# First expert slot normalised from PSUM, 64-row products in pairs, and a new order at the ends of picks and routing

## The chip, the cores and the metric

The kernel runs on one core of a Trainium2 chip. The metric is the device time of one execution in microseconds. One core has TensorE (PE, with its weight loads shown apart as PEld), VectorE (DVE), ScalarE (ACT), GpSimd (POOL) and SyncE (SP), which issues most DMAs. Each engine works through its own list of instructions in order; they meet only at semaphores. All arithmetic of the main path is in float32.

## What is computed

A small vision tower on 4 images of 64 x 64 pixels: a three-level patch embedding along a Hilbert curve, one attention layer with a class token, and a mixture of 8 experts.

```python
h = tokens(x)                      # 4 x 256 x 192: three levels, fused by Wf
h = concat([cls_tok, h], axis=1)   # 4 x 257 x 192 = 1028 rows
h = h + attention(layernorm(h))    # 8 heads of 24
x = layernorm(h)
route = softmax(x @ router_w + router_b)           # 8 experts
max_prob, max_ind = max(route), argmax(route)
for e in range(8):
    xe = where(max_ind == e, x, 0)
    out += where(max_ind == e, silu(xe @ w1[e]) * (xe @ w2[e]) @ w3[e], 0)
h = h + out * max_prob
```

## The kernel before

The work runs in stages, each engine's part written out by hand in the order in which that engine executes it.

**Picks and tokens (to about 36 us).** GpSimd gathers pixels of the three levels with indirect DMAs. The last 20 columns of level 0 are not gathered but picked by TensorE: `pick_runs(j)`, j from 0 to 9, multiplies one-hot matrices with a table of runs (4 products of 192 columns, float32), and VectorE's `pick(j)` multiplies by a mask and sums. Between the picks TensorE's list has small groups: the class token's products (`class_pair`-like loop over `2 * G`, then `vcls_mm`), the level-2 embedding (`e2_mm`), its fusion (`f2_mm`), the products that end in `wvx_mm`, the turning of level 1's pixels (`turn_images`, which waits for `px1_by_image`), and the level-1 embedding. ScalarE waits for `wvx_mm`, makes four small copies, and only then copies level 1's pixels by image, which signals `px1_by_image`. After the last pick TensorE turns the second half of level 0 (waits for `pick_done`), runs one product of 512 columns whose result nobody reads (`keep_warm`), turns the first half (waits for `px0_by_image`) and starts the tokens.

**Attention (to about 108 us).** A plan by steps; the change does not touch it.

**Routing.** Rows are handled in groups b = 0 to 3 of 256 rows; the last group also has tile `CLS` with the 4 class rows. For each group: VectorE's `second_residual` (statistics), GpSimd's `row_deviations` (`pow`, L523), VectorE's `choose` (logits L1539, best expert), TensorE's `rank`, VectorE's `place_rows` (position of each row, L1563), `keep_probs`, `find_first` (a one-hot matrix of the rows among an expert's first 128), GpSimd's `send_rows` (L574, an indirect DMA that scatters rows to a table in memory), and TensorE's `first_rows`, which gathers slot 0's 128 rows in PSUM by products (`first_mm`).

**Expert slots.** Slot s is 128 rows of one expert; slots 0 to 7 are the first 128 rows of each expert, slots 8 and up take the rest in halves of 64 rows, with weights fetched for them. Two such slots run here. Slot 0's rows come from PSUM, slots 1 to 7 by SP's loads from the table, one behind another, once all rows are sent. For a slot: VectorE's `slot_norm` (L1678 and L1679) writes `xn3`; TensorE's `slot_turn` (L1018) transposes it; ScalarE copies it to `xt3`; TensorE's `slot_up` makes gate and value (192 input channels = one product of 128 rows and one of 64; the 64-row ones of gate and value stand in the two halves of the array; each is 512 columns, float32, so two passes); ScalarE's `slot_gate` (Silu, L1277); VectorE's `slot_hidden` (L1685); TensorE's `slot_turn_hidden` (L1070); ScalarE's copy to `hid_t`; TensorE's `slot_down`; ScalarE's `slot_result`; VectorE's `slot_rows` (L1693 and L1694); GpSimd's indirect DMA to the output (L633). TensorE's list in the steady part is: up(s), turn(s + 1), down(s - 1), turn hidden(s).

The profile shows a product under the line of the helper that issues it (`mm`, L650), and copies by ScalarE under L1115. `area`, `heads` and `w_sb` are large tensors that hold many pieces.

Of the kernel before, what the change touches and what calls it, by code (L numbers as in the profile page):

```python
# [32 lines left out]
B = 4  # L33
# [36 lines left out]
REST = C - P  # L70
assert B * S > E * P and 2 * REST == P
# [44 lines left out]
def build(nc, pix0, runs0, pix1, pix2, idx, idx_row, lwt, wft, bf, cls_tok, wqk, wv, wqt, wproj, wpt, rw, rb, wup, w3,  # L116
          consts, grids, interp2, out):
    with ExitStack() as ctx:
# [142 lines left out]
        xt3, at = carve(at, P, 2, P)  # L261
# [141 lines left out]
        def stage_landed(s):  # L403

            return 16 * 4 * ((s - E) // 2 + 1)

# [108 lines left out]
        def _(pool):  # L515
# [62 lines left out]
            def row_deviations(b):  # L578
                t, n = routed_tiles(b)
                pool.wait_ge(var2_ready, b + 1 if b + 1 < B else B + 1)  # L580
                inverse_deviation(rows[:, t:t + n, C + 1], vare[:, t:t + n], n, rstd2_ready)

            def send_rows(b):
                t, n = routed_tiles(b)

                pool.wait_ge(pos_ready, b + 1)
                pool.wait_ge(prob_ready, b + 1)
                pool.wait_ge(rstd2_ready, b + 1)
                pool.wait_ge(row_ids, 2)
                pool.wait_ge(rows_ready, b + 1 if b + 1 < B else B + 1)  # L590
                if b == 0:
                    pool.wait_ge(empty_out, 16 * (E + 1))
                for i in range(t, t + n):
# [26 lines left out]
            row_deviations(3)  # L620
            send_rows(2)
# [26 lines left out]
        def _(pe):  # L648
# [64 lines left out]
            for i in range(2 * G):  # L713
# [8 lines left out]
            pick_runs(4)  # L722
# [6 lines left out]
            pick_runs(5)  # L729
# [14 lines left out]
            pick_runs(6)  # L744
# [8 lines left out]
            pick_runs(7)  # L753
# [16 lines left out]
            keep_warm(1, bank[4][:, :])  # L770
# [160 lines left out]
            def first_rows(b):  # L931
# [4 lines left out]
                pe.wait_ge(rstd2_ready, b + 1)  # L936
# [70 lines left out]
            first_rows(2)  # L1007
            keep_warm(1, bank[4][:, :])
            rank(3, SPARE["rk", 3])
            keep_warm(1, bank[4][:, :])  # L1010
            first_rows(3)
            count(0, SPARE["cn", 0])
            keep_warm(1, bank[4][:, :])

            def slot_turn(s):
                pe.wait_ge(xn3_ready, s + 1)
                for t in range(2):
# [3 lines left out]
            def slot_up(s):  # L1021
# [4 lines left out]
                for i in range(2):  # L1026
                    rest = slice(i * REST, (i + 1) * REST)
                    mm(bank[i][:, :], xt3[rest, 1, :], wup_sb[rest, at + 2 * HID:at + 3 * HID], True, False)
                mm(bank[0][:, :], xt3[:, 0, :], wup_sb[:, at:at + HID], False, True).then_inc(up1_mm, 1)
                mm(bank[1][:, :], xt3[:, 0, :], wup_sb[:, at + HID:at + 2 * HID], False, True).then_inc(up2_mm, 1)  # L1030

            def more_up(s):
# [3 lines left out]
                for i in range(2):  # L1036
                    rest = slice(i * REST, (i + 1) * REST)
                    for j in range(2):
                        cols = slice(j * SEG, (j + 1) * SEG)
                        mm(bank[i][cols, :], xt3[rest, 1, cols], stage_up[rest, s % 2, j, 2 * HID:3 * HID], True, False)  # L1040
# [780 lines left out]
```

## Time and profile before

| | |
|---|---|
| runs, us | 183.39, 183.55, 185.72; median 183.55 |
| the profiled execution, us | 182.65, around a span of 180.5 |
| mean granted TensorE clock | 0.996 |
| busy: PE, PEld | 168.6 us (93%), 115.1 us (64%) |
| busy: DVE, ACT, POOL | 104.6 us (58%), 68.4 us (38%), 53.2 us (29%) |
| slots, from first norm to end | 121.3 to 180.5 us |

The profile lists groups of instructions with their start, the time that they took together and, in square brackets, how long the engine had been idle before and what ended that. A matmul's own time includes its way through the array, so several in a row start closer together than their times say; the distance between starts tells what a pass costs. A float32 product shows as two passes.

### The profile page before, as it was taken

The page shows a single profiled execution, that of the slowest core. Times are in us where ns is not written, and L with a number is a line of the kernel's source. Part 1 is how long each engine was busy: PE and PEld are TensorE (multiplying, and loading weights), DVE is VectorE, ACT ScalarE, POOL GpSimd, SP SyncE. Part 2 cuts the span into 40 slices and gives each one's busy share as a digit, 9 for nine tenths or more (in the row PEclk, how much of TensorE's full clock was granted, in tenths as well). Part 3 has the DMA queues.
Part 4 walks back from the last instruction along what each step waited for, and adds up shares of the span by engine and source line. Part 5 has one row for each costly group of instructions (what it writes and reads, how often), then busy time and mean ns, then how long its engine had stood idle before and what let it go on. Part 6 is the DMA issues. An engine that isn't in the chain of part 4 may idle for free. (4 is left out here: it accounts for less than half of the span.)

```text
span 180.5 us, 3525 instructions
## 1 busy us (share of the span) xinstructions
PE 168.6 (93%) x1212; PEld 115.1 (64%) x1212; DVE 104.6 (58%) x349; ACT 68.4 (38%) x188; POOL 53.2 (29%) x82
## 2 busy tenths in 40 slices
PE   7999999899879999999999899999989999999980
PEld 3989897687646866566666556653456666554460
DVE  6899535296575477656999896947333323332321
ACT  2140022326436646435355561452234433343420
POOL 6877777033120101001204223462011122032222
PEclk9999999999999999999999999999999999999998
DMA  5991000099999999999701001021122799500001
GB/s 175 252 259 22 5 7 4 21 302 267 246 250 265 209 255 419 403 412 407 279 1 48 0 4 44 2 70 45 48 65 53 243 366 365 189 28 26 21 7 31
DMA packets 17952, 27.60 MB, mean 153 GB/s; under 512 B 2236, under 2 KB 13998, under 8 KB 17931
## 3 DMA queue, kind: packets, MB, share of 16 engines
q1 hardware_dynamic: 16114, 24.58, 45.5%
q0 software_dynamic: 1632, 2.07, 4.2%
q10 hardware_dynamic: 184, 0.68, 1.1%
q8 instruction: 12, 0.20, 0.5%
q14 instruction: 10, 0.07, 0.1%
HBM read 18.40 MB, written 9.11 MB: 152 GB/s over the span
## 5 line engine op out<-in xcount | busy, mean ns | idle before, releaser
L1473 DVE TENSOR_REDUCE nmax<-psum 128x2 f32<-128x512 f32 x32 | 20.4, 683 | 8.4 <-PE psum L650 8.4
L650 PE MATMUL psum<-wup_sb,area 64*128 64x512 f32 (+1 forms) x64 | 24.3, 629 | 0.3
L517 POOL DMA_INDIRECT area<-pix,idx_sb x22 | 21.4, 975 | 7.1 <-issue 6.0
L633 POOL DMA_INDIRECT out<-area,y_row x10 | 9.9, 990 | 45.5 <-DVE area L1694 36.9
L1198 ACT ACTIVATE area<-psum 128x512 f32<-128x512 f32 x32 | 17.2, 598 | 15.6 <-PE psum L650 15.6
L650 PE MATMUL psum<-heads,wqk_sb 96*128 96x257 f32 (+1 forms) x80 | 19.5, 371 | 0.7 <-ACT heads L1115 0.5
L650 PE MATMUL psum<-heads 32*128 32x256 f32 x256 | 18.3, 399 | 1.6 <-DVE nmax L1473 1.5
L1115 ACT ACTIVATE area<-psum 128x256 f32<-128x256 f32 (+6 forms) x27 | 13.1, 488 | 14.7 <-PE psum L1018 6.7
L1685 DVE TENSOR_TENSOR area<-area,psum 128x512 f32<-128x512 f32 x10 | 6.9, 686 | 18.7 <-ACT area L1277 15.9
L650 PEld LDWEIGHTS psum<-heads,wqk_sb 96*128 96x128 f32 x80 | 12.9, 189 | 6.1 <-issue 4.0
L650 PE MATMUL psum<-w_sb,wup_sb 128*128 128x192 f32 x80 | 16.5, 356 | 0.0
L650 PEld LDWEIGHTS psum<-heads 32*128 32x128 f32 x256 | 11.8, 183 | 6.5 <-issue 5.6
L650 PEld LDWEIGHTS psum<-wup_sb,area 64*128 64x128 f32 (+1 forms) x64 | 7.9, 187 | 11.6 <-issue 10.4
L650 PEld LDWEIGHTS psum<-w_sb,wup_sb 128*128 128x128 f32 x80 | 14.1, 206 | 0.9 <-issue 0.9
L602 POOL TENSOR_TENSOR over<-nm_pad,tok_x 128x8 f32<-128x8 f32 x8 | 1.6, 204 | 37.7 <-DVE nm_pad L1487 37.7
L1277 ACT ACTIVATE area<-psum 128x512 f32<-128x512 f32 x10 | 6.0, 597 | 16.7 <-PE psum L650 16.7
L650 PE MATMUL psum<-w_sb,area 128*128 128x192 f32 x64 | 11.8, 328 | 0.5 <-ACT area L1115 0.5
L574 POOL DMA_INDIRECT routed_rows<-rows,pos_i x9 | 8.9, 989 | 9.0 <-DVE rows L1569 4.2
L650 PEld LDWEIGHTS psum<-w_sb,area 128*128 128x128 f32 x64 | 10.2, 190 | 0.7 <-ACT area L1115 0.7
L1349 DVE TENSOR_TENSOR w_sb<-psum,w_sb 128x384 f32<-128x384 f32 x10 | 5.5, 555 | 8.0 <-PE psum L650 8.0
L650 PE MATMUL psum<-heads,area 128*64 128x192 f32 (+2 forms) x64 | 9.0, 471 | 0.7 <-ACT area L1115 0.7
L1693 DVE TENSOR_SCALAR y_row<-area 128x1 int32<-128x1 f32 x10 | 1.5, 154 | 13.8 <-ACT o_bf L1115 13.8
(192 smaller groups left out, 280.9 us busy)
## 6 DMA issues: line engine op xcount, KB each, us to landing
routed_rows<-empty SPq DMA_DIRECT2D x8, 882.0 KB, 13.2
wup_sb<-wup SPq DMA_DIRECT2D x8, 768.0 KB, 16.0
w_sb<-w SPq DMA_DIRECT2D x8, 384.0 KB, 17.0
heads<-wup SPq DMA_DIRECT2D x4, 768.0 KB, 5.5
heads<-w SPq DMA_DIRECT2D x4, 384.0 KB, 7.2
area<-routed_rows SPq DMA_DIRECT2D x7, 98.0 KB, 1.9
k<-consts ACTq DMA_DIRECT2D x1, 654.5 KB, 4.3
wqk_sb<-wqk SPq DMA_DIRECT2D x1, 384.0 KB, 6.3
```

The source lines that it names most:

```text
L517: pool.indirect_dma_start(out=dst, out_offset=None, in_=src, in_offset=bass.IndirectOffsetOnAxis(ap=idx_sb[:, col:col + 1].bitcast(U32), a ...
L574: pool.indirect_dma_start(out=scratch, out_offset=bass.IndirectOffsetOnAxis(ap=pos_i[0:n, t:t + 1].bitcast(U32), axis=0), in_=rows[0:n, t, ...
L602: pool.tensor_tensor(over[:, r, :, :], nm_pad[:, r, :, DEN:P:HP], less, ALU.subtract).then_inc(over_ready, 1)
L633: pool.indirect_dma_start(out=out, out_offset=bass.IndirectOffsetOnAxis(ap=y_row[:, i:i + 1].bitcast(U32), axis=0), in_=y[:, i, :], in_off ...
L650: return pe.matmul(dst, lhs, rhs, start=first, stop=last)
L1115: return act.activation(dst, src, ACT.Copy)
L1198: act.activation(pt[:, h, :, 0:N], T_BANK[head][:, :].rearrange("p (j n) -> p j n", j=HALVES), ACT.Exp).then_inc(pt_ready, 1)
L1277: act.activation(gate[:, :], bank[0][:, :], ACT.Silu).then_inc(gate_ready, 1)
L1349: dve.tensor_tensor(picked, bank[PICK_BANK[j % len(PICK_BANK)]][:, 0:2 * RUN * B * V0] .rearrange("p (i c t) -> p i c t", i=2, t=RUN), pla ...
L1473: dve.tensor_reduce(nmax[:, head // HG % 2, :, head % HG], S_BANK[head][:, :].rearrange("p (i n) -> p i n", i=HALVES), AX_X, ALU.max, nega ...
L1685: dve.tensor_tensor(hid[:, :], gate[:, :], bank[1][:, :], ALU.mult).then_inc(hid_ready, 1)
L1693: dve.tensor_scalar(y_row[:, i:i + 1], xs[:, at + 3:at + 4], float(NO_ROW), None, ALU.add)
```

## The change

1. **Slot 0.** `slot_norm(0)` reads the gathered rows from PSUM (waits for `first_mm`) and no longer waits for ScalarE's copy to `xs`; ScalarE makes this copy after the norm, for the later residual.
2. **Slots 0 and 1.** TensorE turns slot 0's hidden values ahead of slot 1's up-products; ScalarE copies them ahead of slot 1's gate. A keep-warm product shrinks from 256 to 128 columns.
3. **Slots 2 to 7.** The 64-row products of an even slot and of the odd slot behind it stand together (`slot_rest(s)`, `slot_rest(s + 1)`), then come the 128-row ones of each slot in its turn (`slot_full`). Odd slots from 3 on use banks 5 and 6 (`up_banks`), `xt3` has two buffers, and norm, transposes and copy run two slots ahead instead of one.
4. **Routing.** The last inverse deviations are split in two; `choose(3)` comes before `find_first(2)`, `keep_probs(3)` before `place_rows(3)`; `first_rows(2)` moves behind `rank(3)`; keep-warm products there shrink; GpSimd waits for the positions last.
5. **Picks.** Each of picks 4 to 7 moves one group ahead on TensorE, pick 4 on VectorE ahead of the class values; the keep-warm product before the first half of level 0 is gone.

The core of the diff:

```diff
+            class_pair(0)
+            class_pair(1)
+
+            pick_runs(4)
+            class_pair(2)
+            class_pair(3)
...
-            pick_runs(6)
+            pick_runs(7)
             for t in range(2):
                 mm(small[0:B, 32:32 + E], xt1[:, t, :, N], rwc_sb[:, t, :], t == 0, t == 1)
...
-            pick_runs(7)
             pe.wait_ge(px1_by_image, 1)
...
             turn_images(bank[6], px0b[:, 1, :, :, :].rearrange("p b g v -> p b (g v)"), L0, px0_t)
-            keep_warm(1, bank[4][:, :])
...
             row_deviations(2)
             row_deviations(3)
+            row_deviations(4)
             send_rows(2)
...
             keep_warm(1, bank[4][:, :], 256)
-            first_rows(2)
             keep_warm(1, bank[4][:, :])
             rank(3, SPARE["rk", 3])
-            keep_warm(1, bank[4][:, :])
+            first_rows(2)
+            keep_warm(1, bank[4][:, :], 256)
             first_rows(3)
             count(0, SPARE["cn", 0])
-            keep_warm(1, bank[4][:, :])
+            keep_warm(1, bank[4][:, :], 384)
...
+        def up_banks(s):
+            return (bank[5], bank[6]) if PAIRED <= s < E and s % 2 else (bank[0], bank[1])
...
+            def slot_full(s):
+                at = s * 3 * HID
+                for i, up in ((0, up1_mm), (1, up2_mm)):
+                    mm(up_banks(s)[i][:, :], xt3[:, s % 2, 0, :], wup_sb[:, at + i * HID:at + (i + 1) * HID], False, True)\
+                        .then_inc(up, 1)
...
             slot_turn(0)
             keep_warm(1, bank[4][:, :], 256)
-            slot_up(0)
+            slot_rest(0)
+            slot_full(0)
             slot_turn(1)
-            keep_warm(1, bank[4][:, :], 256)
-            pe.wait_ge(hid_ready, 1)
-            slot_up(1)
+            keep_warm(1, bank[4][:, :], 128)
             slot_turn_hidden(0)
+            slot_rest(1)
+            slot_full(1)
             slot_turn(2)
             slot_down(0)
             slot_turn_hidden(1)
-            for s in range(2, E):
-                slot_up(s)
-                slot_turn(s + 1)
+            slot_turn(3)
+            for s in range(PAIRED, E):
+                if s % 2 == 0:
+                    slot_rest(s)
+                    slot_rest(s + 1)
+                slot_full(s)
+                if s + 2 <= E:
+                    slot_turn(s + 2)
                 slot_down(s - 1)
...
+            act.wait_ge(xn3_ready, 1)
             copy(xs[:, 0:ROW], FIRST_ROWS[:, 0:ROW]).then_inc(first_in, 1)
...
                 for i in range(n):
+                    if t + i == CLS:
+                        dve.wait_ge(rstd2_ready, B + 1)
                     last = dve.scalar_tensor_tensor(out=logits[:, i, :], in0=h2_x[:, t + i, :],
...
             keep_probs(2)
+            choose(3, None)
             find_first(2)
-            choose(3, None)
+            keep_probs(3)
             place_rows(3, SPARE["rk", 3])
-            keep_probs(3)
             find_first(3)
...
-                    dve.wait_ge(first_in, 1)
+                    dve.wait_ge(first_mm, 1)
```

TensorE's list in the middle of the picks, before. `rwc_sb,heads` and `k_cls,wqt_sb` are the group that ends in `wvx_mm`, `w_sb,wup_sb` is a pick, `k,area` is the turning of level 1's pixels:

```order
L650 MATMUL psum<-w_sb,wup_sb 128x192 [waits picked_ready,run_hot_ready]
L650 MATMUL psum<-w_sb,wup_sb 128x192 x3
L650 MATMUL psum<-rwc_sb,heads 4x8 x2
L650 MATMUL psum<-k_cls,wqt_sb 96x4 x4
L650 MATMUL psum<-w_sb,wup_sb 128x192 [waits picked_ready,run_hot_ready]
L650 MATMUL psum<-w_sb,wup_sb 128x192 x3
L679 MATMUL psum<-k,area 96x128 [waits px1_by_image]
```

The same place on TensorE in the changed kernel, from the fusion of level 2 (`bf_sb,k`) on:

```order
L658 MATMUL psum<-bf_sb,k 64x192
L658 MATMUL psum<-w_sb,wup_sb 128x192 [waits picked_ready,run_hot_ready]
L658 MATMUL psum<-w_sb,wup_sb 128x192 x3
L658 MATMUL psum<-rwc_sb,heads 4x8 x2
L658 MATMUL psum<-k_cls,wqt_sb 96x4 x4
L687 MATMUL psum<-k,area 96x128 [waits px1_by_image]
```

A pick that stood between the two groups now stands ahead of both. ScalarE's list at this place is the same before and after; here as before, with the copies that answer `wvx_mm` ahead of the one that turns the pixels by image:

```order
L1115 ACTIVATE wvx_sb<-psum 96x2x8 [waits attn_w_in,wvx_mm]
L1115 ACTIVATE wvx_sb<-rwc_sb 96x2x8
L1115 ACTIVATE wproj_sb<-psum 128x2x8
L1115 ACTIVATE tok_x<-psum 4x8
L1115 ACTIVATE area<-area 128x8x4x12 [waits px1_in]
```

Nothing moved there: the copy for level 1 still comes fifth.

TensorE's list for slots 1 and 2 before, from slot 1's up-products on. `wup_sb,area` 128x512 is an up-product, L1070 a hidden transpose, L1018 a slot's transpose, `w_sb,area` a down-product:

```order
L650 MATMUL psum<-wup_sb,area 128x512 [waits xt3_ev,w1_in,hid_ready]
L650 MATMUL psum<-wup_sb,area 128x512 x3
L1070 MATMUL psum<-k,area 128x128 [waits hid_ready]
L1070 MATMUL psum<-k,area 128x128 x3
L1018 MATMUL psum<-k,area 128x128 [waits xn3_ready]
L1018 MATMUL psum<-k,area 128x128
L650 MATMUL psum<-w_sb,area 128x192 [waits hid_t_ev]
```

And TensorE in the changed kernel, for slots 1 and the pair of 2 and 3:

```order
L1089 MATMUL psum<-k,area 128x128 [waits hid_ready]
L1089 MATMUL psum<-k,area 128x128 x3
L658 MATMUL psum<-wup_sb,area 128x512 [waits xt3_ev,w1_in]
L658 MATMUL psum<-wup_sb,area 128x512 x3
...
L1032 MATMUL psum<-k,area 128x128 [waits xt3_ev,xn3_ready]
L1032 MATMUL psum<-k,area 128x128
L658 MATMUL psum<-wup_sb,area 128x512 [waits xt3_ev,w2_in]
L658 MATMUL psum<-wup_sb,area 128x512
L658 MATMUL psum<-wup_sb,area 128x512 [waits xt3_ev,w3_in]
L658 MATMUL psum<-wup_sb,area 128x512 x3
```

The hidden transposes come first; in the pair, two 64-row products of slot 2, two of slot 3 (behind the wait for w3) and two of 128 rows of slot 2 follow each other.

VectorE at the end of routing in the changed kernel, where `find_first(2)` (`area<-pos_i,area` 128x256) stood before the first logits:

```order
L1604 RECIPROCAL rows<-prob_s 128x2 [waits pexp_ready]
L1574 SCALAR_TENSOR_TENSOR logits<-h_x,rows,rb_sb 128x8 [waits pexp_ready,rstd2_ready]
L1574 SCALAR_TENSOR_TENSOR logits<-h_x,rows,rb_sb 128x8
L1574 SCALAR_TENSOR_TENSOR logits<-h_x,rows,rb_sb 128x8 [waits rstd2_ready]
...
L1586 TENSOR_TENSOR chosen<-topi,k 128x24 [waits dve_done]
L1610 TENSOR_TENSOR area<-pos_i,area 128x256 [waits pos_ready]
L1604 RECIPROCAL rows<-prob_s 128x3 [waits pexp_ready]
L1594 TENSOR_TENSOR place<-psum,chosen 128x24 [waits rank_mm]
```

Only the third logit operation waits for the class rows' deviation.

## Rows read from the trace of the kernel before

**Rows 1.** The page, part 2: granted TensorE clock in 40 slices, in tenths
```profile
PEclk9999999999999999999999999999999999999998
```
**Rows 2.** A window of one slot: start:end, us, then busy PE, PEld, DVE, ACT, POOL, clock, DMA, GB/s
```profile
138.80:143.76 4.96, 4.96 (x24) 3.08 (x23) 1.68 (x5) 1.91 (x4) 0.99 (x1) 1.00 0.59 178
```
**Rows 3.** Timeline of TensorE in the picks: start, us, engine, line, what, count [idle before]
```profile
25.09 1.55 PE L650 MATMUL psum<-w_sb,wup_sb 128*128 128x192 f32 x8
26.47 0.60 PE L679 MATMUL psum<-k,area 128*96 128x128 f32 x4
...
32.12 0.62 PE L679 MATMUL psum<-k,xn_rows 128*48 128x128 f32 x4 [0.39 <-DVE xn_rows L1355]
32.58 1.02 PE L650 MATMUL psum<-k 128*128 128x512 f32 x2
33.44 0.60 PE L679 MATMUL psum<-k,xn_rows 128*48 128x128 f32 x4
```
**Rows 4.** Timeline of ScalarE at `wvx_mm`
```profile
25.27 0.18 ACT L1115 ACTIVATE wvx_sb<-psum 96x16 f32<-96x16 f32 x1 [2.16 <-PE psum L650]
...
25.57 0.53 ACT L1115 ACTIVATE area<-area 128x384 f32<-128x384 f32 x1
```
**Rows 5.** Timeline of VectorE: last pick, last pixels by image
```profile
31.52 0.55 DVE L1355 TENSOR_REDUCE xn_rows<-w_sb 128x24 f32<-128x384 f32 x1
...
32.54 0.18 DVE L1415 COPY xn_rows<-area 128x24 f32<-128x24 f32 x1 [0.33 <-DMA area<-pix,idx_sb]
```
**Rows 6.** Timeline of TensorE: the longest wait in attention
```profile
53.79 0.41 PE L650 MATMUL psum<-heads,q_cls 128*32 128x257 f32 x2 [1.07 <-DVE heads L1493]
```
**Rows 7.** Timelines of GpSimd and VectorE in the last group's routing
```profile
115.19 0.86 POOL L523 TENSOR_TENSOR rows<-vare,half_neg 128x3 f32<-128x3 f32 x1 [3.02 <-DVE vare L1529]
116.08 0.50 DVE L1539 SCALAR_TENSOR_TENSOR logits<-h_x,rows,rb_sb 128x8 f32<-128x8 f32 x3 [0.17 <-POOL rows L523]
118.59 0.18 DVE L1563 TENSOR_REDUCE pos_i<-place 128x3 int32<-128x24 f32 x1
119.63 0.96 POOL L574 DMA_INDIRECT routed_rows<-rows,pos_i  x1 [0.95 <-DVE pos_i L1563]
```
**Rows 8.** Timelines around slot 0; last, one line's instructions (min/median/max ns)
```profile
119.42 1.45 PE L650 MATMUL psum<-rows,area 128*128 128x196 f32 x6
121.28 0.38 DVE L1678 TENSOR_SCALAR area<-area 128x192 f32<-128x192 f32 x1 [1.92 <-ACT area L1115]
122.13 0.38 PE L1018 MATMUL psum<-k,area 128*128 128x128 f32 x2
L1435 DVE TENSOR_SCALAR xn_rows<-psum,mv,rstd x8: 469/472/476, 38.3 to 43.2; 128x192 f32<-128x192 f32 x8
```
**Rows 9.** Timelines of VectorE and TensorE, slots 1 to 3
```profile
126.00 0.38 DVE L1678 TENSOR_SCALAR area<-area 128x192 f32<-128x192 f32 x1 [0.81 <-DMA area<-routed_rows]
127.67 3.04 PE L650 MATMUL psum<-wup_sb,area 64*128 64x512 f32 x8
131.87 1.57 PE L650 MATMUL psum<-w_sb,area 128*128 128x192 f32 x8 [0.47 <-ACT area L1115]
138.23 0.63 PE L1070 MATMUL psum<-k,area 128*128 128x128 f32 x4
```
**Rows 10.** Timeline of weight loads in slot 2's up-products
```profile
133.83 0.30 PEld L650 LDWEIGHTS psum<-wup_sb,area 64*128 64x128 f32 x4
134.89 0.30 PEld L650 LDWEIGHTS psum<-wup_sb,area 128*128 128x128 f32 x2 [0.76 <-issue]
135.43 0.19 PEld L650 LDWEIGHTS psum<-wup_sb,area 128*128 128x128 f32 x1 [0.24 <-issue]
```
**Rows 11.** Output stores: one send of GpSimd, the rewrite of its buffer, landing times
```profile
150.19 0.98 POOL L633 DMA_INDIRECT out<-area,y_row  x1 [4.69 <-DVE area L1694]
158.72 0.41 DVE L1694 SCALAR_TENSOR_TENSOR area<-o_bf,area 128x192 f32<-128x192 bf16 x1
DMA to landing us min/median/max: 2.2/2.3/6.7
```

More of the change, by code:

```diff
@@ L578, in row_deviations @@
             def row_deviations(b):
-                t, n = routed_tiles(b)
-                pool.wait_ge(var2_ready, b + 1 if b + 1 < B else B + 1)
+                t, n, _ = tiles(b)
+                pool.wait_ge(var2_ready, b + 1)
                 inverse_deviation(rows[:, t:t + n, C + 1], vare[:, t:t + n], n, rstd2_ready)
@@ L584, in send_rows @@
                 t, n = routed_tiles(b)
-                pool.wait_ge(pos_ready, b + 1)
-                pool.wait_ge(prob_ready, b + 1)
-                pool.wait_ge(rstd2_ready, b + 1)
+                last = b if b + 1 < B else B
                 pool.wait_ge(row_ids, 2)
-                pool.wait_ge(rows_ready, b + 1 if b + 1 < B else B + 1)
+                pool.wait_ge(rows_ready, last + 1)
+                pool.wait_ge(rstd2_ready, last + 1)
                 if b == 0:
                     pool.wait_ge(empty_out, 16 * (E + 1))
+                pool.wait_ge(prob_ready, b + 1)
+                pool.wait_ge(pos_ready, b + 1)
                 for i in range(t, t + n):
@@ L712, in _, with class_pair @@
                 mm(bank[6][:, 0:G * P], xcp[:, t, :], wv_pad[:, t, :, :].rearrange("p h d -> p (h d)"), t == 0, t == 1)
-            for i in range(2 * G):
+            def class_pair(i):
                 for t in range(2):
@@ L935, in first_rows @@
                 pe.wait_ge(prob_ready, b + 1)
-                pe.wait_ge(rstd2_ready, b + 1)
+                pe.wait_ge(rstd2_ready, b + 1 if b + 1 < B else B + 1)
                 pe.wait_ge(rows_ready, b + 1 if b + 1 < B else B + 1)
@@ L1307, in _ @@
             slot_turned_hidden(1)
-            for s in range(2, E + 1):
-                slot_step(s)
+            slot_turned(3)
+            for s in range(PAIRED, E):
+                slot_gate(s)
+                if s + 2 <= E:
+                    slot_turned(s + 2)
+                slot_result(s - 1)
+                slot_turned_hidden(s)
+            slot_step(E)
             while_used(act, used_slots(act), E + 1, slot_step, slot_result)
@@ L1393, in _ @@
             spread_hot(4)
+            pick(4)
             dve.wait_ge(vcls_mm, 1)
@@ L1410, in _ @@
             last.then_inc(vcls_ev, 1)
-            for j in range(4, TURNS):
+            for j in range(5, TURNS):
                 pick(j)
@@ L1675, in slot_norm @@
                 after_slots(dve, xt3_t, s)
-                x, at = xs[:, s * ROW:s * ROW + C], s * ROW + C
-                mean, rstd = xs[:, at:at + 1], xs[:, at + 1:at + 2]
+                row = FIRST_ROWS[:, 0:ROW] if s == 0 else xs[:, s * ROW:(s + 1) * ROW]
+                x, mean, rstd = row[:, 0:C], row[:, C:C + 1], row[:, C + 1:C + 2]
                 dve.tensor_scalar(xn3[:, 0:C], x, mean, rstd, ALU.subtract, ALU.mult)
@@ L1709, in _ @@
             slot_hidden(1)
+            slot_norm(3)
             slot_rows(0)
-            for s in range(2, E + 1):
-                slot_step(s)
+            for s in range(PAIRED, E):
+                if s + 2 <= E:
+                    slot_norm(s + 2)
+                slot_hidden(s)
+                slot_rows(s - 1)
+            slot_step(E)
             while_used(dve, used_slots(dve), E + 1, slot_step, slot_rows)
```

29 lines of the change are left out of this document (16 added, 13 removed).

## Prediction

> **What bounds the kernel now.** I read the page first. The TensorE clock line stays at full rate until the last slice [rows 1], so what follows is counted at the full clock. I then cut the end of the run, where the ten slots of the expert layer run one after another, into windows from one up-product to the next. TensorE is busy for 4.96 of 4.96 us in a window, VectorE for 1.68, ScalarE for 1.91 [rows 2]: a slot lasts as long as TensorE's own list. The same holds in the pick stage, where TensorE's groups follow each other without a hole up to the wait at 32.12 [rows 3]. So I walked TensorE's list in three places, and wherever it waits I asked which engine answers last. The chain of waits on the page was of no use, since it follows GpSimd's own queue.
>
> **Part 1, picks (a loss of about 0.3 us).** The pick products, two class pairs and the reordering on VectorE are the same work in another order, so they cost nothing where TensorE has no hole. One move does open a hole. Before, the group that ends in `wvx_mm` stands ahead of pick 7. ScalarE answers it with four small copies from 25.27 and then turns the level-1 pixels by image, 25.57 to 26.10 [rows 4], all under pick 7 (25.09 to 26.47). TensorE's transposes at 26.47 find them ready [rows 3]. Now pick 7 stands ahead of that group and the transposes directly behind it. The group ends near 26.47, ScalarE takes its 0.18 us reaction plus 0.30 plus 0.53, the pixels are ready at 27.5, and with 0.05 to 0.1 us from a result to TensorE (VectorE's 32.07 to TensorE's 32.12 in [rows 3, 5]) the transposes start at 27.6 instead of 26.47: 1.1 us later. Nothing between there and the last pick can absorb it. The last pick's sum, 31.52 to 32.07 [rows 5], moves to 32.64 to 33.19, and the transposes that wait for it from 32.12 to 33.24.
>
> Against this, the 512-column keep-warm product at 32.58 goes [rows 3]. It held the last transposes back until 33.44, although their pixels were in order at 32.72 (32.54 plus 0.18) [rows 5]. Now they follow the first four directly: 33.24 plus the 0.46 that lies between 32.12 and 32.58 gives 33.70. That is 0.26 later than 33.44, and with the extra hand-over I take 0.3. The bounds: if ScalarE's block were hidden, the transposes could start near 32.85, a gain of 0.55; if every boundary cost 0.1 more, a loss of 0.5. I stay near the loss, because the queue order on ScalarE is fixed and its times are all measured. Attention behind it is the same work and moves as a block.
>
> **Part 2, routing (a gain of about 0.45 us to the first slot, 0.6 us to the sent rows).** The last inverse deviations are one GpSimd operation of 3 columns, 115.19 to 116.05, and VectorE's logits start at 116.08 right behind [rows 7]. Split, the first two columns can start at 114.6 (their variance is ready when VectorE has finished the 128-row tile) and the last column ends at about 115.95. Two of three logit operations then run before it, and the third ends at 116.1 instead of 116.58: 0.45 us. The move of `find_first(2)` behind `choose(3)` is needed for that, and fills time in which VectorE waited for the ranks. The ranks need no longer wait for a row product and a second keep-warm product. Positions (ready 118.77, [rows 7]) and the first-slot products (start 119.42, [rows 8]) both come 0.45 earlier. The send of these rows started 0.86 after the positions, since it also needs the probabilities, which VectorE wrote after them. In the new order the positions are last, so another 0.1 goes: the sends, and the loads of slots 1 to 7 behind them, move by 0.55 to 0.6 us. GpSimd's own spacing of 1.27 between sends stays.
>
> **Part 3, the first two slots (1.5 us with part 2's share inside).** The norm of slot 0 took ScalarE's copy first (0.33) and began at 121.28. It will read PSUM at 120.5. A 192-column operation of this kind costs 0.472 from PSUM and 0.375 from SBUF [rows 8], so it gives back 0.1 to 0.15 and ends at 121.2. The Trainium skill (VectorE: DVE Perf Modes, "The TRN2 errata") charges a PSUM source 120 cycles against 58 and no doubled rate, an estimate of 0.17 us here; with that figure in place of the row the sum would be the same. That is because TensorE is then held by its keep-warm product of 384 columns, which ends near 121.47. The slot's transposes start there instead of at 122.13: 0.66 earlier, and the up-product likewise.
>
> Next, slot 1's rows decide: their norm began at 126.00, when they landed [rows 9], and goes to 125.4. Slot 0's hidden values follow at 125.9 and are done at 126.6. TensorE used to start slot 1's up-products at 127.67, then turned slot 0's hidden values, and stood idle 0.47 before slot 0's down-product at 131.87, since ScalarE had still to copy them [rows 9]. With the turn first (126.7 to 127.2) slot 1's up-products start at 127.3, end at 130.2, and the down-product finds its input copied. From there: slot 2's transposes 0.21, down-product 1.3, slot 1's hidden transposes 0.45, slot 3's transposes 0.21, so the products of slot 2 start at 132.6 instead of 133.83 [rows 10]. That is 1.25, and slot 3's transposes, 0.21, are already done, which gives 1.46. Slot 3's 64-row products must wait for ScalarE's two copies behind slot 1's hidden transposes; I find them ready at 133.5, when slot 2's 64-row products end: a stall of 0 to 0.1. Sum of the part: 1.4.
>
> **Part 4, the 64-row products in pairs (a gain of 1.26 us).** In a slot, the 64-row weight loads come at 133.83 and the first full-height load at 134.89, behind a gap of 0.76 [rows 10]. In between run two rounds of 512 columns. A round costs 0.43, as the later full-height passes show (a load of 0.19 and a gap of 0.24 each); two are 0.86, so 0.20 is lost. The first full-height pass takes 0.54 (134.89 to 135.43), 0.11 too much. At the entry, four transposes from 138.23 at 0.11 each end at 138.67 and the next products start at 138.80, where the window begins [rows 9, 2], 0.11 too much again. So a change between the two heights and back costs about 0.42, and 4.96 less this is what the passes themselves add up to. Slots 2 to 7 changed six times; in pairs they change three times: 3 x 0.42 = 1.26. Bounds: 0 if the loss came with each slot's products and not with the change, 1.26 if all goes. The Trainium skill (TensorEngine Tiling (Array Packing), "Key Properties") says that a change of tiling mode drains TensorE, which is the upper end; the row's 0.76 gap agrees. Slots 8 and 9 keep their order. The other engines have over 2 us of free time per slot [rows 2], and loads two slots ahead are early: slots 1 to 7 come in one after another in the time of a few slots, and the norm of slot 1 is the last one that a load held back [rows 9].
>
> **Sum.** 0.3 - 1.4 - 1.26 = about -2.4 us (part 2 is counted in part 3: all that it does reaches the end through the first slots). The profiled execution took 182.65 around its span of 180.5; the changed one would take 180.3. The median of the three runs is 183.55, 0.9 above the profiled one, so I forecast **181.2 us**.
>
> **Rivals.**
> *A, the hole in the picks is hidden* (0.1): ScalarE's copies turn out short or the pixels' last gather decides. For it: the gather landed only at 32.5. Against it: the answer chain of 1.1 us is longer than what is free. Gain 3.2, 180.4 us.
> *B, pairing saves nothing or half* (0.15): the loss is tied to 64-row loads and not to the change of height. For it: 0.1 of the 0.42 is a weight load that shows in any order. Against it: the gap of 0.76 stands before the full-height load, while the four 64-row loads come together [rows 10]. Gain 1.1 to 1.8, 181.8 to 182.5 us.
> *C, the clock falls* (0.05), the case on the other side: TensorE now pauses for 1.1 us at 26.5 and loses a keep-warm product at 32.6. If the granted clock went to its lower level, the work between 27.6 and 33.2, 5.0 us of it, would take up to twice as long. At 5.0 us lost, less the 2.4 won, the time is 186.2 against 183.55, slower by 1.4%; it decides as soon as more than 2.4 us of work runs at the lower level. Against it: a wait of 1.07 us at 53.79 left the clock at full [rows 6, 1].
> *D, the stores* (0.05): the output of slot 3 was sent at 150.19 while expert weights were streaming and took up to 6.7 us to land [rows 11]. VectorE may not write that buffer again before it has landed. The rewrite came at 158.7 [rows 11] and comes at about 157.5 (slot 6's pair, started 151.9, and 5.6 us behind it); the stream of weights moves by only 0.3, so I expect the landing at 156.6 and 0.9 us of slack. If it is used up, up to 1 us is lost: 182.2 us.
> *The forecast itself* has 0.65.
>
> **How the numbers follow.** The forecast's own uncertainty is 0.2 us for part 1, 0.3 for part 3, 0.2 for part 4 and 0.4 for the median. Case A reaches down to 180.1 and case B up to 182.6, so the range is 180.0 to 182.8. Two per cent, about what a measurement of this kernel can tell from no change, is 179.9 on the lower side: only case A together with everything else going well reaches it, 0.08. Slower by over 2% (187.2) needs case C and more: 0.02. Within 2%: 0.90.
>
> **What would show it.** Part 1: in the changed profile, ScalarE's by-image copy starts near 27.0, TensorE shows an idle of 1 us before the transposes behind it, and the second group of 48-row transposes starts at 33.7, not before 33.4. Part 2: a single-column GpSimd operation near 115.9 (plus part 1's 0.3) and the first load of slot rows 0.6 after its relative place before, no later. Part 3: TensorE has no hole at slot 0's down-product; slot 2 starts 1.25 earlier relative to attention's end. Part 4: in slots 2 to 7, two slots in 9.5 us instead of 9.93, and one gap of about 0.76 per pair. Wrong would be: a token stage that starts earlier than before, pairs that last 9.9, or a granted clock below full between 26 and 36.

## The result, and the profile after

| | before | changed |
|---|---|---|
| median, us | 183.49 (20 executions) | 182.91 (20 executions) |
| from the lowest to the highest | 183.07 to 185.91 | 180.58 to 184.06 |
| the profiled execution, its span | 182.65, 180.5 | 182.31, 180.4 |

The ratio is 0.9946, 95% interval 0.9925 to 0.9966: 0.3 to 0.8% faster, within 2%. Executions over 1.5% above the fastest of the same kernel are left out of the ratios and of the medians in the experiments (the changed kernel has 182.77 without them), but not of this table. The forecast was 181.2, with a range of 180.0 to 182.8. The sign is right, the median lies just above the range, and three quarters of the forecast gain are missing. Yet in the profiles the compute ends 1.96 us earlier. I go through the profile in the order of the prediction and end where it stopped looking.

**Picks.** TensorE in the changed kernel, in the columns of [rows 3]:

```profile
26.10 0.87 PE L658 MATMUL psum<-k_cls,wqt_sb 128*96 128x4 f32 x8
27.91 0.64 PE L687 MATMUL psum<-k,area 128*96 128x128 f32 x4 [0.93 <-ACT area L1140]
...
33.60 1.06 PE L687 MATMUL psum<-k,xn_rows 128*48 128x128 f32 x8 [0.39 <-DVE xn_rows L1387]
```

and ScalarE, whose copies hold it up, as in [rows 4]:

```profile
27.01 0.18 ACT L1140 ACTIVATE wvx_sb<-psum 96x16 f32<-96x16 f32 x1 [2.16 <-PE psum L658]
...
27.32 0.54 ACT L1140 ACTIVATE area<-area 128x384 f32<-128x384 f32 x1
```

The hole is there, named by its releaser: 0.93 us of idle TensorE until ScalarE has written level 1's pixels by image. But the last transposes start at 33.60, 0.36 later than the forecast 33.24. That is not the hole. The first 16 passes of 192 columns (8 products) take longer, before any reordered work; one row of TensorE from the kernel before and one from the changed kernel:

```profile
5.66 4.22 PE L650 MATMUL psum<-w_sb,wup_sb 128*128 128x192 f32 x16
```

```profile
5.69 4.64 PE L658 MATMUL psum<-w_sb,wup_sb 128*128 128x192 f32 x16
```

Same work, 4.22 against 4.64. In the trace such passes first start 0.32 apart and from some moment on 0.16 apart. That moment was about 8.4 here and 9.3 there, and at just these moments the trace's record of the granted clock begins, with 1.00 (8.43 and 9.31). The windows by stretch print 1.00 before it too, but the passes there go at half the pace, as they would at the lower of the clock's two levels. The moment differs between executions (the 16 took from 4.22 to 5.46 in the profiles of this study), so I measure what follows from the last variance of attention on (VectorE's last BATCH_NORM_STATS2), not from zero: 114.39 before, 114.99 changed.

**Routing.** GpSimd in the changed kernel, columns as in [rows 7]:

```profile
115.16 1.20 POOL L529 TENSOR_TENSOR rows<-vare,half_neg 128x2 f32<-128x2 f32 x2 [2.40 <-DVE vare L1562]
117.10 1.03 POOL L580 DMA_INDIRECT routed_rows<-rows,pos_i  x1 [0.74 <-POOL rows L529]
118.43 0.97 POOL L580 DMA_INDIRECT routed_rows<-rows,pos_i  x1 [0.30 <-issue]
...
122.23 0.91 POOL L580 DMA_INDIRECT routed_rows<-rows,pos_i  x1 [0.31 <-issue]
```

and VectorE:

```profile
114.99 0.35 DVE L1554 BATCH_NORM_STATS2 stat<-psum 4x6 f32<-4x192 f32 x1
...
116.11 0.51 DVE L1574 SCALAR_TENSOR_TENSOR logits<-h_x,rows,rb_sb 128x8 f32<-128x8 f32 x3
...
118.50 0.18 DVE L1598 TENSOR_REDUCE pos_i<-place 128x3 int32<-128x24 f32 x1
```

The logits stand at 116.11 and the positions at 118.50, where they were at 116.08 and 118.59 in an execution that was 0.6 ahead: gains of 0.57 and 0.69. The five sends now follow one another without a wait for positions; the last starts 7.24 after the variance instead of 7.77 (122.16 minus 114.39). That is 0.53.

**First slots.** VectorE and then TensorE, which answer to [rows 8, 9]:

```profile
120.83 0.49 DVE L1713 TENSOR_SCALAR area<-psum 128x192 f32<-128x192 f32 x1 [1.55 <-PE psum L658]
...
126.12 0.38 DVE L1713 TENSOR_SCALAR area<-area 128x192 f32<-128x192 f32 x1 [1.24 <-DMA area<-routed_rows]
```

```profile
127.37 0.75 PE L1089 MATMUL psum<-k,area 128*128 128x128 f32 x4
128.05 3.04 PE L658 MATMUL psum<-wup_sb,area 64*128 64x512 f32 x8
130.93 0.38 PE L1032 MATMUL psum<-k,area 128*128 128x128 f32 x2
131.15 1.47 PE L658 MATMUL psum<-w_sb,area 128*128 128x192 f32 x8
```

The down-product of slot 0 at 131.15 has no idle in front of it, where there had been 0.47. Slot 2's products start at 133.24: 18.25 after the variance, before 19.44 (133.83 minus 114.39).

**Pairs.** Weight loads in the first pair, as in [rows 10], and windows of the three pairs and of the way to slot 8, as in [rows 2]:

```profile
134.11 0.33 PEld L658 LDWEIGHTS psum<-wup_sb,area 64*128 64x128 f32 x4 [0.57 <-issue]
135.20 0.30 PEld L658 LDWEIGHTS psum<-wup_sb,area 128*128 128x128 f32 x2 [0.76 <-issue]
```

```profile
133.24:142.81 9.57, 9.57 (x45) 6.11 (x44) 3.15 (x9) 3.97 (x9) 2.04 (x2) 1.00 0.28 73
142.81:152.34 9.53, 9.53 (x45) 6.17 (x44) 3.36 (x10) 3.82 (x8) 1.97 (x2) 1.00 1.01 366
152.34:161.65 9.31, 9.31 (x43) 6.00 (x42) 2.85 (x8) 3.43 (x7) 1.97 (x2) 1.00 0.43 160
```

The gap of 0.76 ahead of the full-height load comes once per pair, and pairs last 9.5. The Trainium skill (TensorEngine Tiling (Array Packing), "Key Properties") has TensorE drain when its tiling mode changes; the trace agrees, with this gap of 0.76. From slot 2 to slot 8 it is 28.41 us. Before, it was 29.78 (163.61 minus 133.83). Of these 1.37, 0.21 are slot 3's transposes, which now stand ahead of slot 2, so 1.16 are left for the pairs.

**The end.** GpSimd's last store in the changed kernel, and all DMA traffic from 175 to 182 us (GB/s in 40 slices of 0.175 us, the queues' packets, and the issue with its us to landing):

```profile
175.51 0.98 POOL L641 DMA_INDIRECT out<-area,y_row  x1 [1.91 <-DVE area L1731]
```

```profile
GB/s 0 0 9 0 0 0 47 0 0 0 0 142 177 49 0 0 0 0 0 26 0 0 9 0 0 0 0 0 0 0 0 0 0 0 0 0 0 0 0 0
...
q8 instruction: 1, 0.02, 1.2%
...
out<-area,y_row POOLq DMA_INDIRECT x1, 4.0
```

The same in the kernel before, from 176 to 182 us (slices of 0.15; slot 8's store is still arriving in the first four):

```profile
177.47 0.98 POOL L633 DMA_INDIRECT out<-area,y_row  x1 [1.91 <-DVE area L1694]
```

```profile
GB/s 21 278 62 10 0 0 0 0 0 0 31 0 55 10 0 0 0 0 0 0 242 92 26 0 0 109 0 0 0 0 0 0 0 0 0 0 0 0 0 0
...
out<-area,y_row POOLq DMA_INDIRECT x1, 2.3
```

Here is the missing time. The last store is issued 1.96 earlier, but takes 4.0 us to land instead of 2.3. The burst at 176.9 to 177.4 is the store; behind it comes a single late packet at 178.4. Of the store's 16 parts, 15 had landed by 177.77 and the last at 179.55. The queue named "instruction", by which engines read their program, has one transfer of 16 KB in that stretch, from 177.10 to 178.46. Slot 8's store had a late part as well, in both kernels (before: 15 parts by 177.53, one at 178.73; changed: 174.93 and 176.10), but nobody waited for it. What is new is that the last store has one.

### The profile page after: what moved, and what is told of

Same layout as the page of the kernel before. It is cut to its first block and busy times, and to the rows that moved or that the text cites. A ratio compares the mean times of both kernels' runs of the same rounds, so it can differ in the third digit from the quotient of the medians.

```text
span 180.4 us, 3534 instructions
## 1 busy us (share of the span) xinstructions
PE 165.9 (92%) x1210; PEld 115.5 (64%) x1210; DVE 104.6 (58%) x349; ACT 68.2 (38%) x188; POOL 53.4 (30%) x83
## 5 line engine op out<-in xcount | busy, mean ns | idle before, releaser
L658 PE MATMUL psum<-wup_sb,area 64*128 64x512 f32 (+1 forms) x64 | 23.5, 616 | 0.1
L658 PE MATMUL psum<-area,heads 128*32 128x257 f32 x128 | 9.0, 386 | 0.0
```

Of the source, the lines that this page charges most:

```text
L658: return pe.matmul(dst, lhs, rhs, start=first, stop=last)
```

## Experiments

What stood open was whether the compute gain is real in most executions, and what the late part of the last store waits for. The name "late part" is used below for a 16th part that lands over 1 us behind the other 15. The runs were measured in four series, each with the kernel before beside it (183.4 in the first, 183.6 to 183.8 in the others), so differences of medians across series are good to a few tenths at best.

### 1. No code for unused slots, in both kernels

The kernel is built for up to 16 slots. Each engine's code for slots 10 to 15 stands nested in branches, and ten slots are used.

```diff
         def while_used(eng, used, s, step, finish):
 
-            if s == SLOTS:
+            if s == E + 2:
                 finish(s - 1)
```

after_short:

> The changed kernel with the nested code for slots 10 to 15 left out (this input uses ten slots, so nothing that runs is left out, only the code that the program jumps over at its end). Theory T (the end is one late piece of the last store, behind a read of code that the jump asks for): the last store is issued as before at about 175.5 and lands whole in about 2.3 us instead of 4.04, so the time falls by about 1.8, to 180.3 to 181.2. Rival C (the store's landing of 4 us is the store's own, e.g. two stores 5.8 us apart, or the output's addresses): landing still about 4 us, time 182.4 to 183.2. Rival V (executions outside the profile compute longer than the profiled one): also 182.4 to 183.2, but with a landing of 2.3 in the profile.

before_short:

> The kernel before with the same code for slots 10 to 15 left out. Theory T: in the kernel before the late piece was that of slot 8's store (landed 178.7, ahead of the end), so nothing is to be had: 183.0 to 183.7, last store issued at about 177.5, landing 2.3. The difference to after_short is then the gain of the compute, 2.0 to 2.4. Rival C and V: 183.0 to 183.7 too, but less than 1 us above after_short.

Measured: after_short 180.68 (180.18 to 181.34), ratio to before 0.9862 (0.9839 to 0.9886); before_short 183.16, ratio 0.9983 (0.9967 to 0.9999). The last store of after_short (issued 175.76), from 175 to 182 us:

```profile
GB/s 0 0 0 0 0 0 0 0 0 0 0 0 0 234 75 0 0 0 0 0 0 0 0 0 0 0 0 0 0 0 0 0 0 0 0 0 0 0 0 0
...
out<-area,y_row POOLq DMA_INDIRECT x1, 2.3
```

One burst, no late packet, no instruction transfer. Leaving code out takes 2.1 us from the changed kernel and 0.2 to 0.3 from the one before. The difference between the two, 2.5 us by the medians and 2.2 by the ratios, is what the change does to the compute. Theory T stands; C and V fall.

### 2. A later store

```diff
                 pool.wait_ge(y_ready, s + 1)
+                if s == E + 1:
+                    for _ in range(2):
+                        pool.memset(nm_pad[:, :, :, :], 0.0)
+                        pool.drain()
```

after_late_store:

> The changed kernel with two memsets of 0.53 us each on GpSimd between the last y being ready and the last store, whose values nobody reads: the last store is issued 1.1 to 1.3 later, at about 176.7. Theory T: the late piece waits for a read of code that ends at a fixed time (about 179), so that the end moves by much less than the delay: 182.7 to 183.3, landing 2.3 to 3.2. Rival C: all of the delay is seen, 184.0 to 184.3, landing 4.0. Rival V: 184.0 to 184.3 too.

The same on after_short:

> after_short with the two memsets ahead of the last store that cost 2.0 in the profile of after_late_store (last store 7.75 instead of 5.77 after VectorE's last product of gated values) and 0.6 in its time. Theory T (without the reads of code nothing but the store's own landing stands behind it): all of it is seen, 182.5 to 182.9. Rival V (something else at a fixed time closes the program): less than 1.2 of it, 180.7 to 181.9.

Measured: 183.54 (182.50 to 184.22) and 182.56 (182.10 to 183.19). GpSimd in after_late_store:

```profile
176.51 0.52 POOL L643 MEMSET nm_pad<- 128x512 f32 x1 [1.69 <-DVE area L1735]
177.36 0.52 POOL L643 MEMSET nm_pad<- 128x512 f32 x1 [0.33 <-issue]
178.70 0.98 POOL L645 DMA_INDIRECT out<-area,y_row  x1 [0.81 <-issue]
```

The delay is 2.0 rather than the 1.1 to 1.3 I had expected (178.70 is 7.75 behind VectorE's last product of gated values, in the changed kernel it is 5.77), since each drain costs time too. Without the unused code 1.88 of it is seen in the median; with it only 0.8, which is above the range that I had given for the shorter delay. So the store of the changed kernel could be 2 us later at a cost of under 1: its issue alone does not set the end. Its landing in this profile was 2.3, as T needs.

### 3. Whose code

The same cut for TensorE alone, and for the other four alone (a parameter `end` of `while_used`, `E + 2` instead of `SLOTS`).

> The changed kernel with the code for slots 10 to 15 left out of TensorE's program alone (none of it runs with this input). In the profile of the changed kernel TensorE's branch over that code takes 3.5, at 172.9, and two reads of 16 KB on the instruction queue stand around it. Theory T1 (it is the reading of TensorE's code that delays a piece of the last store): no branch of 3.5, the instruction queue two reads of 16 KB shorter, landing 2.3, time 180.4 to 181.0 as after_short. Theory T2 (another engine's reads): 182.4 to 183.2, landing near 4.

> The changed kernel with that code left out of the programs of the other four engines and kept in TensorE's. T1: TensorE's branch of 3.5 stays and with it the late piece, 182.4 to 183.2. T2: 180.4 to 181.0.

Measured: pe_short 181.39 (181.01 to 181.72), no late part; others_short 182.59 (180.56 to 183.01), landing 4.5 in its profile. The branch that jumps over the nested code, on TensorE's queue (x times: ns min/median/max, first to last start), in the changed kernel, in others_short and in pe_short:

```profile
L425 PEldq COMPARE_BRANCH  x2: 77/1786/3496, 165.9 to 172.9; - x2
```

```profile
L425 PEldq COMPARE_BRANCH  x2: 77/1844/3612, 166.0 to 173.0; - x2
```

```profile
L425 PEldq COMPARE_BRANCH  x1: 77/77/77, 166.3 to 166.3; - x1
```

T1 holds. TensorE's long branch and the late part go together. The other engines' branches over the same code took under 0.1 us. The 12 times of others_short fall in two groups, four from 180.56 to 181.35 and eight from 182.38 to 183.01, as the changed kernel's own do (180.58 and 181.55, the other 18 from 182.31). I read this as most executions having the late part and a few missing it, which only the profiled ones show. pe_short's median is 0.7 above after_short's, but they come from different series, and the ratios to the kernel before, 0.9872 (0.9827 to 0.9917) and 0.9862, do not tell them apart.

### 4. A later jump

TensorE's queue runs ahead of its products, so it jumps at 172.9, though its last product ends at 174.3. One wait moves the jump, in the whole kernel with all its code:

```diff
+            def more_last(s):
+
+                more_down(s)
+                pe.wait_ge(down_mm, s + 1)
+
             more_step(E)
-            while_used(pe, used, E + 1, more_step, more_down)
+            while_used(pe, used, E + 1, more_step, more_last)
```

> The changed kernel, whole, with one wait more: TensorE waits for its own last product before it jumps over the code for unused slots. Its queue runs ahead of its products: in the profile of the changed kernel it jumps at 172.9 and the last product ends at 174.3, so the jump moves to about 174.4. Theory T1: the second read of TensorE's code, which starts 4.2 after the jump (172.89 to 177.10), moves to 178.6, behind the last store, all of which lands 2.3 after its issue at 175.5; the first, 1.0 after the jump, moves to 175.4 to 176.5 and is over before the store's packets or costs them under 0.5. TensorE is ready at 178.0 to 178.7, so the program ends at 178.6 to 179.2: 180.5 to 181.2. Rival (the read nearest the store delays it wherever it lies): the first read now delays a piece, 182.0 to 183.0. Rival E (the program's end waits for TensorE's second read as well): 182.4 or more.

Measured: 181.64 (180.45 to 181.79), ratio to before 0.9857 (0.9802 to 0.9912). TensorE's branches, and the last store (issued 175.86) from 175 to 182 us:

```profile
L425 PEldq COMPARE_BRANCH  x2: 77/1897/3717, 166.2 to 175.0; - x2
```

```profile
GB/s 0 0 0 0 0 94 0 47 0 0 0 0 0 48 203 49 9 0 0 0 0 0 0 0 0 94 0 0 0 0 0 0 0 0 0 47 0 0 0 0
...
q8 instruction: 2, 0.03, 2.1%
...
out<-area,y_row POOLq DMA_INDIRECT x1, 2.5
```

The jump came at 175.0. The start of the first read of 16 KB moved to 175.99, where it delayed one part by 0.3 (landing 2.5), that of the second to 179.45, behind the store. With all its code in place this version keeps most of the gain: 2.1 us under before and 1.1 under the changed kernel, for one wait behind which TensorE has no more products. The expectation was 180.5 to 181.2, and 181.64 lies above it. In this profile the compute began later (last variance 115.33), and the branch ends at 178.7, behind the store's last part at 178.41. Whether the program's end (179.2) waits for the branch was not tried.

### 5. The picks as before

Order of TensorE and VectorE as before, keep-warm product of 512 columns back; on the changed kernel and on after_short.

> The changed kernel with the picks of TensorE and VectorE in the order of before and its 512-column keep-warm product put back. Both theories: level 0's last transposes at 33.3 to 33.5 and the tokens from 34.4 to 34.5 if the start is that of the profile of before (0.6 to 0.7 less than in the changed kernel, of which 0.3 is the hole and the rest the start), or at 34.7 to 34.8 if TensorE's rate rises as late as it did there. The last store is issued 0.3 to 0.7 earlier, at 174.8 to 175.2. Theory T: the code is read when TensorE jumps, which moves with the compute, so the landing stays near 4 us and the time falls by 0.3 to 0.7: 182.2 to 182.6. Rival (the end set by something at a fixed time): 182.9, no change.

> after_short (no code for slots 10 to 15) with the picks of TensorE and VectorE in the order of before and the 512-column keep-warm back. Measured by the last variance of attention, at the same moment of TensorE's rise to full speed. The prediction's price for the new order of the picks, 0.3: 180.4. The profile of the changed kernel read alone, 0.69: 180.0. Theory S (most of the 0.69 is the later rise of TensorE's rate, and the new order costs 0 to 0.2): 180.5 to 180.7, the same as after_short.

Measured: 181.82 (180.42 to 182.68), ratio to before 0.9924 (0.9892 to 0.9955), and 180.74 (179.87 to 182.49). The first looks like a gain of 0.9 from undoing part 1, though the intervals of the two ratios overlap. The second, with no long branch on TensorE, shows none: 180.74 against 180.68, from six executions each. I had expected a landing near 4; in the profile of after_old_picks only slot 8's store has a late part (176.25), and the last one landed in 2.3. Its distance from jump to last store is the same as in the changed kernel and in the one before, 2.62 (before 2.61). What differs is how long the branch took; here the kernel before, then after_old_picks:

```profile
L419 PEldq COMPARE_BRANCH  x2: 77/2131/4185, 167.8 to 174.9; - x2
```

```profile
L425 PEldq COMPARE_BRANCH  x2: 77/2024/3972, 165.6 to 172.6; - x2
```

The second read starts 0.7 to 0.8 behind the branch's end. With a branch of 3.5 or 3.6 (changed, others_short) that is 1.6 to 1.7 after the last store's issue, and the store has a late part; with 3.97 or 4.19 (after_old_picks, before) it is 2.15 and 2.3, and it has none. So a few tenths in the branch decide. What sets its length is not shown.

The price of the order itself, from VectorE's second pick to its first token statistics, in which the start drops out: 26.33 in the changed kernel, 26.33 to 26.74 in eight more with the new order, 27.31 in one. With the old order 26.09 in two, 26.83 and 26.93 in the other two, where TensorE and VectorE stood 0.8 longer ahead of pick 4, which now comes one group earlier. What that wait ended on was not tried. So the new order costs 0.24 against the undisturbed old one and about nothing on average of these 14 profiles.

### 6. The other parts, one undone at a time

All three on after_short (180.68), in another series. The distance from the last variance to the last store is the better measure: in seven versions with all of parts 2 to 4 it lies between 60.45 and 60.58.

```diff
-                if s % 2 == 0:
-                    slot_rest(s)
-                    slot_rest(s + 1)
+                slot_rest(s)
                 slot_full(s)
```

> after_short with each slot's 64-row products directly ahead of its own full-height ones, for slots 2 to 7; xt3's second buffer, the second pair of banks and all else stay. The prediction's term of 1.26 (three changes of height saved at 0.42): from the first to the last pair of slots the distance grows from 28.4 to 29.7, the time to 181.8 to 182.1. Rival B (pairing saves nothing, and the gain of slots 2 to 8 is from the second buffer): 180.7.

Measured: 182.29 (181.43 to 182.61). From the last variance to the last store it is 61.75 (177.81 minus 116.06), in after_short 60.45: 1.30. From slot 2's first product to slot 8's it is 29.57 (163.96 minus 134.39) instead of 28.41, so the pairs themselves give 1.16; the other 0.14 arises ahead of slot 2. Its weight loads show the gap in every slot:

```profile
135.45 0.30 PEld L658 LDWEIGHTS psum<-wup_sb,area 128*128 128x128 f32 x2 [0.76 <-issue]
...
140.41 0.30 PEld L658 LDWEIGHTS psum<-wup_sb,area 128*128 128x128 f32 x2 [0.76 <-issue]
```

Rival B falls. The median rose by 1.6, to just above the expected 182.1; in the profile a part of that is the start (VectorE's second pick at 11.42, in after_short at 10.66).

Routing undone (three powers together, `choose(3)` behind `find_first(2)`, first rows ahead of the rank, waits and keep-warm products as before, except the one ahead of slot 0):

> after_short with the end of the routing (three powers in the prologue, order of choices, first rows, ranks and their keep-warm products) as before. The prediction's term for the sends and the first slot, 0.45 to 0.6: last send 0.5 to 0.6 later against the last variance, time 181.1 to 181.3. Rival (the rows of slot 1 are hidden and only the first slot counts, or GpSimd's power ahead of the first send costs as much as it gives): 180.7 to 180.9.

Measured: 181.40 (180.46 to 181.87). GpSimd's power of three columns is back, and the third send waits for positions again:

```profile
116.76 0.86 POOL L529 TENSOR_TENSOR rows<-vare,half_neg 128x3 f32<-128x3 f32 x1 [3.02 <-DVE vare L1560]
...
121.19 0.96 POOL L580 DMA_INDIRECT routed_rows<-rows,pos_i  x1 [0.95 <-DVE pos_i L1594]
```

The last store is 61.03 behind the last variance: 0.58. The last send stands 7.77 behind it, as in both kernels with the old routing, against 7.24 or 7.25 in the new one. The medians alone (180.46 to 181.87 here) would not show a difference.

First slots undone (ScalarE's order and the keep-warm product ahead of slot 0 are put back too):

```diff
             slot_turn(1)
-            keep_warm(1, bank[4][:, :], 128)
-            slot_turn_hidden(0)
+            keep_warm(1, bank[4][:, :], 256)
+            pe.wait_ge(hid_ready, 1)
             slot_rest(1)
             slot_full(1)
+            slot_turn_hidden(0)
...
-                    dve.wait_ge(first_mm, 1)
+                    dve.wait_ge(first_in, 1)
...
-                row = FIRST_ROWS[:, 0:ROW] if s == 0 else xs[:, s * ROW:(s + 1) * ROW]
+                row = xs[:, s * ROW:(s + 1) * ROW]
```

> after_short with slot 0 normalised from the copy in SBUF and the turning of its gated values behind slot 1's up products, with the keep-warm columns of before there; order of routing, double buffer, banks and pairing stay. The prediction's term of 1.2 to 1.4: pair 2/3 starts 1.2 later against the last variance, time 181.9 to 182.1. Rival (slot 1's rows, which land at the same time in both, set the start of slot 2): 180.7 to 181.2.

Measured: 181.76 (181.19 to 181.96), last store 61.53 behind the variance: 1.08. The hole of 0.47 is back:

```profile
132.02 1.57 PE L658 MATMUL psum<-w_sb,area 128*128 128x192 f32 x8 [0.47 <-ACT area L1141]
```

My expectation of 1.2 to 1.4 was set too high: the prediction's 1.4 has routing's share of 0.45 inside, so 0.95 was its price for this part. The three terms, each undone alone, add up to 2.96 (1.30, 0.58 and 1.08), more than the 2.57 that they give together, so they overlap.

## Why the prediction was wrong

**What bounds the kernel: right for the slots, incomplete for the end.** TensorE's list does set the time from slot 2 to the last product. Behind it stand ScalarE, VectorE, the store and its landing, and the prediction never looked at those.

**Part 1: the mechanism right, the size right against an undisturbed old order, and not what it did to the median.** 0.24 was measured for the forecast 0.3. The other 0.45 of the 0.69 that the two profiles show is the start. Rival A did not happen: the hole is there. That the old order loses 0.8 at an earlier place in two of four profiles (the new one 1.0 in one of ten) was not seen.

**Part 2: right.** Forecast 0.45 for positions and 0.6 for the sent rows; measured 0.69 for the positions, 0.53 for the last send and 0.58 with the part undone. One detail differs: the first send now waits 0.74 behind the power, and GpSimd's spacing of 1.27 carries that to the last.

**Part 3: right in sum.** Forecast 1.4. Slot 2 starts 1.19 earlier against the variance, and slot 3's transposes of 0.21 are done by then. The norm from PSUM took 0.49, its forecast 0.472. Two steps missed by 0.1 to 0.2: slot 0's transposes came 0.90 earlier and not 0.66, slot 1's norm 0.48 and not 0.6.

**Part 4: right.** Forecast 1.26, measured 1.16 between slots 2 and 8, with the pairs undone and against the kernel before alike. Rival B did not happen.

**The compute's sum: right.** Forecast from parts 2 to 4: 2.66. From the last variance to the last store, it went from 63.09 to 60.52, 2.57. With the unused code out of both kernels the medians differ by 2.5, against 2.4 with part 1 in the forecast.

**The step that failed** is the last one, "the changed one would take 180.3": it carried the compute's gain to the program's end as if the last store's landing were a constant. [Rows 11] gave 2.3 as the median, and 6.7 as the greatest, and I used that spread only for slot 3's store, as rival D. D did not happen. The term that was mis-sized is the landing of the last store: taken as unchanged at 2.3, measured 4.0, because TensorE reads 16 KB of code near the end. In the profile the span is 180.4, where 180.5 less 2.36 was forecast. Of these 2.2, 1.8 are the landing, 0.3 the start (the last variance came 0.6 later, 0.3 was forecast) and 0.1 the compute. Rows that point at the risk were there: in the kernel before, two stores were in flight in the last 5 us and one had a late part already, TensorE's last branch took 4.2, and the chain of waits that I had put aside as useless ends in the very store. They did not give the size: it hangs on a branch of 3.5 in place of 4.2, for which no row before gave a reason.

**The clock, rival C:** the windows of the slots stay at 1.00 in the changed kernel, and behind the idle of 0.93 at 27.9 the 8 passes of a pick (28.39) took 1.47, as the same ones did at 26.91 in the kernel before. It did not happen.

## What to carry to other kernels

A gain on the bounding engine arrives at the end only if everything behind it moves along, so follow the last output to its last byte landed, and list what else uses the DMA engines then, reads of code for a long jump included. Where executions differ in their start and in their tail, compare two profiles by intervals from a common event, and undo a part in a version whose tail is quiet: with the late part in play, undoing the picks seemed to win 0.9, and without it won nothing that could be told.

## What the runs showed of the hardware

- A branch over the code of six unused slots took TensorE's queue 3.4 to 4.2 us (77 ns where it does not jump far, and 40 to 63 ns on each of the other four engines over the same slots). A read of 16 KB starts 1.0 after the jump, another 0.7 to 0.8 after the branch's end.
- Behind each read of 16 KB that started up to 1.7 us after the issue of one of the last two stores, one of the store's 16 parts came late, and by how much goes with the time from the store's issue to the read's start. Started 0.1 to 0.6 behind the issue it cost 0.3 to 0.6 us, 1.24 to 1.26 behind it 1.1 to 1.6 (slot 8's store, five profiles), 1.6 and 1.7 behind it 1.8 and 2.2 (the last store of the changed kernel and of others_short). Started 2.15 and 2.3 behind it, when the store had all but landed, or about 0.4 ahead of it, it cost nothing. Reads of 8 KB are not needed for it: others_short has none there. Why one part is hit and the others are not, no run shows.
- TensorE's first 16 passes of 192 columns took from 4.22 to 5.46 us in different executions of equal work, since the moment from which they start 0.16 apart instead of 0.32, and from which the trace records the granted clock as 1.00, varies from 8.4 to 11.4 us. That alone moves everything behind it by up to 1.2.
